# Rotary swap in a one-core vision tower: the queries' half is issued by ScalarE, the loads wait for both halves

### Which function is being tuned?

```python
def apply_rope(x):                       # x: queries or keys, 8 heads of 64
    cos, sin = (jnp.cos(freqs), jnp.sin(freqs))
    x1 = x[..., ::2]
    x2 = x[..., 1::2]
    rot = jnp.stack((-x2, x1), axis=-1).reshape(x.shape)
    return x * cos + rot * sin
...
h = _L0_tok_ref(x, ...)                              # conv 16x16, layernorm, dense
h = h + _L0_attn_ref(_layernorm(h, axis=-1), ...)    # rms norm, qkv, rope, softmax
h = h + _L0_ffn_ref(_layernorm(h, axis=-1), ...)     # top 2 of 8 experts
```

### Which lines change?

SyncE keeps the two DMAs of the keys' swap and waits for both swaps of the slot to have landed before it issues the slot's loads. ScalarE issues the two DMAs of the queries' swap; in its slot the first two evictions of the conv, those of the dense layer, the second norm (but for group 1) and the square of the third norm stand ahead of the issue, and the first norm, the third norm, the weight split and all attention work behind it. VectorE makes both sine products first, then the row maximum, then both cosine products.

```diff
--- before.py
+++ after.py
@@ -396,10 +396,14 @@
                     part = slice(i * FC // W2_PARTS, (i + 1) * FC // W2_PARTS)
                     sp.dma_start(w2_sb[:, part, :], w2[:, part, :]).then_inc(w2_in[i], 16)
 
-                def turn(n, side):
-                    sp.wait_ge(crossed_done[side], n + 1)
+                def turn_keys(n):
+                    sp.wait_ge(crossed_done[K], n + 1)
                     for e in range(2):
-                        sp.dma_start(turned[e::2, side, :], crossed[1 - e::2, side, :]).then_inc(turned_in[side], 16)
+                        sp.dma_start(turned[e::2, K, :], crossed[1 - e::2, K, :]).then_inc(turned_in[K], 16)
+
+                def turns_landed(n):
+                    sp.wait_ge(turned_in[K], 32 * n + 32)
+                    sp.wait_ge(turned_in[Q], 32 * n + 32)
 
                 for c in range(0, PARTS, 2):
                     sp.dma_start(shifts[:, c, :, :], shifted_w[:, c, :, :]).then_inc(shifts_in[c], 16)
@@ -412,8 +416,8 @@
                 load_w1(0)
                 for n in range(SLOTS):
                     g, j = divmod(n, PAIRS)
-                    turn(n, K)
-                    turn(n, Q)
+                    turn_keys(n)
+                    turns_landed(n)
                     for c, part in loads(n):
                         load_patches(c, part)
                     if j == 1 and group(g + 1):
@@ -440,6 +444,11 @@
                 act.dma_start(qkv_raw[:, :], w_qkv).then_inc(qkv_in, 16)
                 act.dma_start(wo_sb[:, :, :], w_out).then_inc(attn_in, 16)
                 act.dma_start(wg_sb[:, :], w_gate).then_inc(attn_in, 16)
+
+                def turn_queries(n):
+                    act.wait_ge(crossed_done[Q], n + 1)
+                    for e in range(2):
+                        act.dma_start(turned[e::2, Q, :], crossed[1 - e::2, Q, :]).then_inc(turned_in[Q], 16)
 
                 def leave_conv(g):
 
@@ -559,19 +568,26 @@
                     for c in norm_groups(n, EVICT):
                         if c > 1:
                             leave_conv(c)
+                    for c in norm_groups(n, DENSE):
+                        leave_dense(c)
+                    for c in norm_groups(n, NORM):
+                        if c > 1:
+                            norm2(c)
+                    if j == 1 and group(a):
+                        square_h(a)
+                    if pair(n):
+                        turn_queries(n)
                     if j == 2 and group(a):
                         router_ratio(act, a)
                     for c in norm_groups(n, EVICT):
                         norm1(c)
-                    for c in norm_groups(n, DENSE):
-                        leave_dense(c)
                     for c in norm_groups(n, NORM):
-                        norm2(c)
+                        if c == 1:
+                            norm2(c)
+                    if j == 1 and group(a):
+                        norm3(a)
                     if j == 0 and group(g):
                         split_w1(g)
-                    if j == 1 and group(a):
-                        square_h(a)
-                        norm3(a)
                     if j == 2 and group(a):
                         high_f(act, a)
                     if pair(n - 2):
@@ -681,14 +697,15 @@
                         dve.wait_ge(proj_done, 2 * PAIRS * (g - 1))
                     nc.vector.tensor_tensor(x_lo[g % 2][:, 0:T], normed[:, tokens(g)], x_hi[g % 2][:, 0:T], ALU.subtract).then_inc(x_lo_done, 1)
 
-                def rope(n, side):
-
-                    of = images(psum[:, side_bank(n, side), :])
+                def cross(n, side):
+
                     dve.wait_ge(proj_done, 2 * n + side + 1)
                     if n > 0:
                         dve.wait_ge(rope_done, 2 * n - 1 + side)
-                    nc.vector.tensor_tensor(images(crossed[:, side, :]), of, sin, ALU.mult).then_inc(crossed_done[side], 1)
-                    nc.vector.tensor_tensor(images(straight[:, side, :]), of, cos, ALU.mult).then_inc(straight_done[side], 1)
+                    nc.vector.tensor_tensor(images(crossed[:, side, :]), images(psum[:, side_bank(n, side), :]), sin, ALU.mult).then_inc(crossed_done[side], 1)
+
+                def keep_straight(n, side):
+                    nc.vector.tensor_tensor(images(straight[:, side, :]), images(psum[:, side_bank(n, side), :]), cos, ALU.mult).then_inc(straight_done[side], 1)
 
                 def low_values(m):
                     g, p = divmod(m, PAIRS)
@@ -740,11 +757,13 @@
                     g, j = divmod(n, PAIRS)
                     a = ffn_group(g, j)
                     if pair(n):
-                        rope(n, K)
+                        cross(n, K)
+                        cross(n, Q)
                     if pair(n - 1):
                         row_maximum(n - 1)
                     if pair(n):
-                        rope(n, Q)
+                        keep_straight(n, K)
+                        keep_straight(n, Q)
                     if n == 0:
                         low_values(0)
                         low_values(1)
```

### What does the profiler show before the change?

How to read it: one execution, slowest core, us unless ns; L and a number is a source line. 1 busy time by engine, 2 the same in 40 slices (tenths; PEclk the granted TensorE clock), 3 DMA queues, 4 the chain that set the end, 5 groups by cost and what they waited for, 6 DMA issues and landing times. The chain is left out here.

```text
span 621.3 us, 15836 instructions
## 1 busy us (share of the span) xinstructions
PE 577.5 (93%) x6073; PEld 347.8 (56%) x6073; DVE 489.3 (79%) x758; ACT 427.9 (69%) x678; POOL 434.4 (70%) x432
## 2 busy tenths in 40 slices
PE   9677999999999999789878799999999999999997
PEld 9334556656656665546545355555555555555554
DVE  4344777776757777867558999999999999999996
ACT  0053666655656566536458898988898898989895
POOL 0005566566565666667617799999999899999996
PEclk9798999999999999988799999999999999999999
DMA  8853334234344221323300100000000000000000
GB/s 197 229 142 89 102 109 128 89 101 129 113 127 122 87 89 61 118 81 124 93 22 5 26 2 14 1 14 1 14 1 15 1 0 14 2 14 1 13 2 13
DMA packets 22328, 38.89 MB, mean 63 GB/s; under 512 B 5132, under 2 KB 14476, under 8 KB 22252
## 3 DMA queue, kind: packets, MB, share of 16 engines
q1 hardware_dynamic: 20848, 34.41, 18.7%
q10 hardware_dynamic: 1404, 3.46, 2.2%
HBM read 23.38 MB, written 1.63 MB: 40 GB/s over the span
## 5 line engine op out<-in xcount | busy, mean ns | idle before, releaser
L1263 POOL TENSOR_TENSOR hidden<-act_out 128x392 f32<-128x392 f32 x256 | 268.0, 1067 | 30.2 <-ACT act_out L1220 20.0
L1220 ACT ACTIVATE act_out<-arena,vec 128x784 f32<-128x784 f32 x256 | 234.4, 943 | 32.8 <-DVE arena L175 26.0
L175 DVE TENSOR_TENSOR arena<-psum,scales 128x784 f32<-128x784 f32 x256 | 241.1, 968 | 8.6 <-PE psum L171 4.5
L1128 PE MATMUL psum<-hidden,arena 128*128 128x392 f32 x384 | 157.3, 493 | 0.4 <-POOL hidden L1263 0.4
L796 POOL TENSOR_TENSOR k_sum<-straight,turned 128x392 f32<-128x392 f32 x32 | 34.2, 1069 | 87.4 <-DMA turned<-crossed 87.4
L169 PE MATMUL psum<-f_halves,w_hi 128*128 128x392 f16 x256 | 84.2, 329 | 2.6 <-PEq L213 2.5
L171 PE MATMUL psum<-f_halves,w_lo 128*128 128x392 f16 x256 | 84.3, 329 | 0.0
L170 PE MATMUL psum<-f_halves,w_hi 128*128 128x392 f16 x256 | 84.2, 329 | 0.0
L1128 PEld LDWEIGHTS psum<-hidden,arena 128*128 128x128 f32 x384 | 68.4, 190 | 14.4 <-POOL hidden L1263 0.8
L836 PE MATMUL psum<-arena 120*128 120x392 f32 x128 | 51.8, 539 | 1.1 <-DMA arena<-in_patches 1.1
L170 PEld LDWEIGHTS psum<-f_halves,w_hi 128*128 128x128 f16 x256 | 25.0, 98 | 47.7 <-issue 43.3
(11 more groups left out here) (145 smaller groups left out, 1193.4 us busy)
## 6 DMA issues: line engine op xcount, KB each, us to landing
turned<-crossed SPq DMA_DIRECT2D x128, 98.0 KB, 2.3
arena<-in_patches SPq DMA_DIRECT2D x30, 367.5 KB, 4.3
arena<-in_w SPq DMA_DIRECT2D x16, 256.0 KB, 3.8
scales<-weight_rows SPq DMA_DIRECT2D x8, 392.0 KB, 4.0
out<-result SPq DMA_DIRECT2D x8, 196.0 KB, 1.9
shifts<-in_shifted_w SPq DMA_DIRECT2D x2, 600.0 KB, 10.4
shifts<-in_shifted_w ACTq DMA_DIRECT2D x2, 600.0 KB, 10.9
qkv_raw<-in_w_qkv ACTq DMA_DIRECT2D x1, 768.0 KB, 23.4
```

The source lines that it names most:

```text
L175: nc.vector.tensor_tensor(to[:, c % DEPTH, :].rearrange("p (i t) -> p i t", i=2), psum[:, c % DEPTH, 0:T].unsqueeze(1).broadcast_to([128, ...
L1128: pe.matmul(to, w2_sb[:, c, :], hidden[:, c % HIDDEN, :], start=(c == 0), stop=False).then_inc(down_done, 1)
L1220: nc.scalar.activation(act_out[:, c % DEPTH, :], scaled[:, c % DEPTH, :], ACT.Gelu, bias=vec[:, V_B1 + c:V_B1 + c + 1]).then_inc(gelu_done, 1)
L1263: nc.gpsimd.tensor_tensor(hidden[:, c % HIDDEN, :], act_out[:, c % DEPTH, 0:T], act_out[:, c % DEPTH, T:2 * T], ALU.add).then_inc(hidden_d ...
```

### How fast was the old version?

| | |
|---|---|
| time, median of 3 runs | 621.92 us (618.81 to 624.68) |
| profiled execution, its own time | 623.13 us |
| its span | 621.3 us |
| mean granted TensorE clock | 0.981 of full speed |
| busy in the span | PE 577.5, DVE 489.3, POOL 434.4, ACT 427.9 us |
| attention slots in the span | the first swap is issued at 42.0 us, the last at 301.3 us |
| swap DMAs | 128 of 98.0 KB, median 2.3 us from issue to landing (1.8 to 5.4) |

### Did it help?

New time over old: 1.0099, so slower.

The changed kernel took 629.45 us (median of 21 runs, 623.95 to 634.11), the kernel before 622.54 us (21 runs): a ratio of 1.0099, 95% interval 1.0072 to 1.0127. It is slower by 1%, where 620 us, a little faster, was forecast, and the time lies outside the stated range of 613 to 628. The medians here are of all runs, the ratios and intervals of the fast ones alone: runs more than 1.5% above their kernel's fastest are left out of them, three of the 21 of the changed kernel, the profiled one among them.

What follows compares the result with a forecast made beforehand. The prediction took TensorE to bound most of the 32 attention slots. From 621.9 us it took 4 for the earlier queries' swap and added 2 for ScalarE's issues: 620 us, range 613 to 628.

Steps and rivals of the forecast that it cites:

- an earlier queries' swap is worth about 4 us: Attention slots: queries' swap lands about 1 us sooner; 4 us gained of TensorE's 8.5 us waiting for the queries' high half.
- the issues fit into ScalarE's idle time: Ahead of the inverse: 40 us of issues mostly fit in 46.8 us of waiting; some 14 norm slots add 2 us.
- later loads add nothing: In the slots, loads start later and end nearer the next keys' swap; nothing added for it.
- the keys' swap starts no earlier: The keys' swap, leading to the values' halves and the next projection, starts no earlier; no gain counted there.
- strongest way to the other side: Issues push ACT's chain about 1 us in 14 slots, held loads hit the next keys' swap: 10 us net, 632 us.
- The bound by TensorE: Most attention slots are TensorE-bound (29.81 of 30.00 us busy, 190 to 220 us); a sooner swap gains only TensorE's waits.

### Why was the prediction wrong?

**The main cause.** ScalarE pays for issuing a DMA with its own time, a median of 0.56 us for each of the 64, and it pays in the middle of its chain, behind a wait for DVE's second sine product. With both swaps given back to SyncE and all else as changed the kernel took 622.81 us, 0.9988 of the kernel before. With a wait and two idle DMAs a slot (4 bytes a partition) put on ScalarE in that kernel it took 631.71 us, 1.017 (1.0118 to 1.0223). The wait alone gave 624.2 us, 1.0037 (1.0005 to 1.0069), so most of the cost, about 1.3% or 8 us, comes with the issues, whose bytes are next to none. These 8 us are a difference of two kernels of 12 and 6 runs.

**How it reaches TensorE.** The later norm on ScalarE makes DVE's product late, and the dense layer on TensorE waits for it. In the seven slots of the first norm and slot 2 (where the second norm of group 1 was left behind the issue) TensorE stood idle for 8.5, 9.3 and 8.8 us in the profiles of the three kernels with ScalarE's issues ahead of the norm, and for 4.4 to 5.8 us in the five others, the kernel before (4.4) among them.

**That an earlier queries' swap is worth about 4 us.** Not refuted; no run takes it alone. POOL's wait for that swap fell from 21.5 to 4.4 us, and TensorE's waits for the queries' high half from 2.8 and 5.7 us (matmuls, weight loads) to 2.4 and 2.8 us. The kernel with idle issues, without the early swap, stands at 1.017, the changed one at 1.0099: the difference, 0.7% or 4.4 us, is an estimate of this gain, from two chips and with intervals that overlap.

**That the issues fit into ScalarE's idle time. This step failed.** The forecast took ScalarE's 46.8 us of waiting ahead of the inverse as room for 40 us of issues, read one slot in which the inverse comes right behind, and let 2 us reach the end for some 14 slots where a norm comes behind. The issues and their wait cost about 11 us (1.017 against 0.9988, each beside the kernel before on its own chip), not 2. The idle time is at the inverse; the issues stand ahead of the norms, the weight split and the router's ratio, which come before it. In the seven slots of the first norm, DVE sat waiting for it for 8.8 us and not 2.8, and its product took 899 ns on average and not 566. These slots and slot 2 grew from 70.4 to 77.5 us in the profile; without slot 0, where the clock fell too, from 58.3 to 63.3. In every kernel without issues on ScalarE that product took 566 to 568 ns, and in all three that had them ahead of the norm 899 to 1054 ns. The slots of the third norm, which the forecast counted as just as bad, grew from 50.7 to 53.2 us, but 2.1 us of it lie in one slot, with a low clock. In each of the three kernels with issues ahead of the norms one of these six slots held a low clock and took 10.7 to 11.2 us, in the five others none did; whether the issues bring it about is not shown. With the issues moved behind the norms the product took 567 ns again, yet the kernel still took 626.69 us (1.0068): the inverse, the exponentials and the value halves then came 0.2 to 0.4 us later.

**That later loads add nothing.** Right as far as is shown. With the hold alone the kernel took 623.6 us (0.9993), and without it the changed kernel still took 630.11 us (1.0068); that the hold adds a little beside the issues is not ruled out.

**That the keys' swap starts no earlier.** Right: in slot 22 its first issue begins 0.59 us after the start of the keys' sine product in both kernels, and POOL waits 39.4 us for it in both. The forecast's strongest way to the other side, 632 us, had half of the mechanism right (ScalarE's chain pushed in the norm slots); its other half, held loads in the way of the next swap, shows no cost of its own. It was held the less likely case.

**The bound by TensorE.** A busy share of 29.81 in 30.00 us was read as if only stalls that show could be won or lost. It holds for gains. For losses it gives no cover: the dense layer's waits for the norm's product, 2.9 and 1.5 us from 60 to 320 us, stand in no row of the kernel before.

**The clock.** Over the 21 runs of the changed kernel the time rose by 5.0 us for each 0.01 of mean clock lost. Its mean clock was 0.9736, that of 35 runs of the kernel before 0.9754: about 0.9 us of the 7 by that slope, an estimate. The rest stands at equal clock. The two profiles differ by more, 0.968 against 0.981, by the same slope some 6.5 of the 10.7 us between their spans, so the sums by slot say where time went and not how much the change costs. Why the clock fell near 50 and 200 us (slots 0 and 17) and not in the kernel before stays open: without the hold TensorE stood idle for the same 2.20 us in slot 0 and the clock held. The 3.5 us in slot 31 and the drain go with the clock as well: the three profiles in which this part took 29.7 to 30.1 us (the changed kernel, the one with the wait alone, the one with the issues behind the norms) have one more stretch at the low level some 20 us into it, and the five in which it took 25.6 to 26.7 us have none. Which is cause and which is effect is not shown.

The Trainium skill, page "DMA: Bandwidth & Descriptors", section "Issuing engines are not separate DMA queues", says that DMAs started by different engines run on the same 16 DMA engines, and that a second issuing engine only saves time on the sequencer. The trace agrees: the swaps' landing took a median of 2.3 us before, and that of the queries' swap issued by ScalarE 2.4 us after. What moved was 1.1 us of issuing a slot, from SyncE into ScalarE's order of work.

### What carries over to other kernels?

Moving a DMA's issue to a compute engine moves its issue time into that engine's program order: add the issue (here 0.56 us each) and the wait ahead of it to everything written behind it up to the next real idle time, and look at each kind of slot, not at the one in which it fits. Idle time counts as room only where it lies at the place of the insertion. When a conv or matmul row grows, look at the clock of that stretch before blaming its input.

### What did the runs show of the hardware?

- A DMA issue of ScalarE took a median of 562 ns for 64 partitions of 1568 bytes (98 KB) and 564 ns for 64 partitions of 4 bytes: the time did not depend on the bytes. Single ones took up to 2.2 us.
- SyncE's issues of the queries' swap took a median of 596 ns where ScalarE only waited, and 688 ns where ScalarE issued its idle DMAs in the same slot.
- A DVE product of two SBUF tensors took 0.57 us alone, and 1.32 and 1.20 us where a POOL sum of two SBUF tensors had begun 0.12 and 0.24 us before it; both ended 0.42 to 0.43 us behind POOL's end. In all four slots where the norm's product began behind a POOL sum it ended 0.42 to 0.43 us behind the sum's end. The Trainium skill, page "SBUF — State Buffer", section "SBUF: two separate sides", tells of a port pair that DVE and GpSimd share as an exclusive lock, taken by a DVE operation with two SBUF inputs against a GpSimd operation that reads SBUF, so that the later one waits in full. The trace agrees: the products did not run at half speed beside the sum but ended as if they had run for the most part behind it.
- The run-to-run spread of 10 us of the changed kernel goes in good part with the mean granted clock (correlation -0.77 over 21 runs).
